# Gated delta layer with a ternary FFN: who copies the turned chunks, and where VectorE takes one set of statistics and one weight sum

## The edit

The copy of the second batch of turned chunks 1 and 2 out of PSUM goes from ScalarE to VectorE, where it stands behind the statistics of chunk 2 and between the two halves of chunk 3's normalisation. The statistics of chunk 5 go from behind the first state update to ahead of chunk 1's decay chain. The first weight sum goes from unit 4 of the first FFN group to unit 5.

```diff
+    SPLIT_T = (1, 2)
...
-        T_AT = {4: (3,), 6: (2,), 8: (4,), HT + 2: (1,)}
+        T_AT = {5: (3,), 6: (2,), 8: (4,), HT + 2: (1,)}
...
                 nc.scalar.activation(turned(c)[:, :, 0, :], tiles(t_bank(c, 0)[:, :]), ACT.Copy
                                      ).then_inc(xnT0_ready, 1)
+                if c in SPLIT_T:
+                    return
                 act.wait_ge(tile_T, 2 * c + 2)
...
-            def quick_apply(c):
-
-                for b in range(B):
+            def quick_apply(c, batches=range(B)):
+
+                for b in batches:
...
+            def evacuate_second(c):
+                if c > 1:
+                    dve.wait_ge(v_done, c - 1)
+                dve.wait_ge(tile_T, 2 * c + 2)
+                nc.vector.tensor_copy(turned(c)[:, :, 1, :], tiles(t_bank(c, 1)[:, :])).then_inc(xnT1_ready, 1)
...
             quick_apply(1)
             mean_var(2)
+            evacuate_second(1)
             quick_stats(3)
             apply(2)
             gates(0)
-            quick_apply(3)
+            quick_apply(3, (0,))
+            evacuate_second(2)
+            quick_apply(3, (1,))
             mean_var(4)
...
             apply(4)
+            mean_var(5)
             attn("chain0", 1)
             attn("chain1", 1)
             attn("state", 0)
-            mean_var(5)
             attn("masks", 1)
```

## The computation

```python
def step(S, inp):                       # gated delta rule, scanned over the tokens
    qt, kt, vt, bt, dt = inp
    kv = jnp.einsum('bk,bv->bkv', kt, vt)
    S = bt[:, :, None] * S + dt[:, :, None] * kv
    ot = jnp.einsum('bk,bkv->bv', qt, S)
    return (S, ot)
...
q, k, v = x @ Wq, x @ Wk, x @ Wv
beta, delta = sigmoid(x @ Wb + bb), softplus(x @ Wd + bd)
x = x + scan(step, ...)(layernorm(x)) @ Wo
...
def _quantize(w):
    gamma = jnp.mean(jnp.abs(w))
    return jnp.clip(jnp.round(w / (gamma + EPS)), -1.0, 1.0)
n = layernorm(x)
x = x + (sigmoid(n @ _quantize(w1).T) * (n @ _quantize(w2).T)) @ _quantize(w3).T
```

## The kernel as it stood

| what | value |
|---|---|
| median of 3 runs | 315.82 us (315.8 to 315.84) |
| the profiled execution, its own time | 315.67 us |
| its span in the trace | 313.7 us |
| TensorE matmul busy | 305.7 us, 97% |
| VectorE busy | 253.6 us, 81% |
| ScalarE busy | 187.2 us, 60% |
| GpSimd busy | 181.8 us, 58% |
| chain that ended last | TensorE 66%, GpSimd 12%, VectorE 12%, issue 4%, ScalarE 3%, DMA 2% |
| granted TensorE clock | full in all 40 slices |

### Its profile

The page is one execution under the profiler, slowest core; times in us unless marked ns, Lnnn a source line. Parts: engine busy times, 40 slices in busy tenths (PEclk is TensorE's granted clock), DMA queues, the critical chain, the costliest instruction groups (busy, mean ns, idle before and its releaser), DMA issues.

```text
span 313.7 us, 7357 instructions
## 1 busy us (share of the span) xinstructions
PE 305.7 (97%) x2604; PEld 217.6 (69%) x2604; DVE 253.6 (81%) x553; ACT 187.2 (60%) x416; POOL 181.8 (58%) x424
## 2 busy tenths in 40 slices
PE   7999999999999999979999999999999999999996
PEld 5989779864545444456887744778876448888885
DVE  6879899999979999996867879669677855459985
ACT  3687896888967462633666454347664405776450
POOL 7298335589990586997334897733477402655400
PEclk9999999999999999999999999999999999999999
DMA  7999900567783325710000039200000690000003
GB/s 191 371 390 393 404 32 2 78 123 115 122 120 67 69 33 120 151 68 0 3 3 1 2 62 206 102 2 2 3 2 0 95 240 36 3 2 0 3 0 134
DMA packets 55413, 29.43 MB, mean 94 GB/s; under 512 B 46801, under 2 KB 48337, under 8 KB 55377
## 3 DMA queue, kind: packets, MB, share of 16 engines
q1 hardware_dynamic: 55056, 28.97, 36.4%
q10 hardware_dynamic: 320, 0.00, 0.1%
HBM read 13.89 MB, written 4.19 MB: 58 GB/s over the span
## 4 chain that ended last, share of the span: by engine, by line
PE 66%; POOL 12%; DVE 12%; issue 4%; ACT 3%; DMA 2%; POOLq 0%; DVEq 0%; ACTq 0%
PE ffn L1870 21%; PE pd L1870 7%; PE pd L1785 6%; PE ffn L1785 6%; PE ffn L1587 6%; PE pd L1612 3%; PE lev L1678 3%; PE lev L1799 3%; POOL tot L615 2%; PE ffn L1575 2%; PE lev L1689 2%; DVE w_nat L1186 2%; DMA w12T<-q 2%; POOL tmk L619 2%; PE oc L1799 1%
## 5 line engine op out<-in xcount | busy, mean ns | idle before, releaser
L1870 PE MATMUL ffn<-w_nat,w12T 128*128 128x256 f16 x468 | 63.7, 273 | 2.1 <-DVE q L1436 2.0
L1870 PEld LDWEIGHTS ffn<-w_nat,w12T 128*128 128x128 f16 x468 | 44.7, 98 | 11.4 <-DVE q L1436 3.5
L694 POOL TENSOR_TENSOR xnT<-xnT,q 128x256 f32<-128x256 f32 x28 | 21.2, 758 | 40.7 <-DVE w_nat L1452 20.8
L1756 PE MATMUL ffn<-w_nat,w12T 128*128 128x512 f16 x176 | 39.3, 379 | 0.1
L1785 PE MATMUL ffn<-w3T,w_nat 128*128 128x512 f16 x176 | 38.6, 379 | 0.0
L1870 PE MATMUL ffn<-w_nat 128*128 128x256 f16 x216 | 32.4, 273 | 0.2 <-ACT w_nat L997 0.2
L1785 PEld LDWEIGHTS ffn<-w3T,w_nat 128*128 128x128 f16 x176 | 17.2, 98 | 20.7 <-issue 0.6
L1756 PEld LDWEIGHTS ffn<-w_nat,w12T 128*128 128x128 f16 x176 | 16.7, 98 | 20.7 <-issue 1.5
L1436 DVE SCALAR_TENSOR_TENSOR q<-ffn,w_nat 128x256 f32<-128x256 f32 x33 | 14.0, 423 | 16.9 <-PE ffn L1870 16.4
L1870 PE MATMUL pd<-w_nat 128*128 128x256 f16 x180 | 27.0, 273 | 0.0
L1587 PE MATMUL ffn<-xnT,w_proj 128*128 128x256 f32 x112 | 25.8, 384 | 0.4
(11 more groups left out here) (242 smaller groups left out, 717.0 us busy)
## 6 DMA issues: line engine op xcount, KB each, us to landing
x_sb<-in_L_attn_x_dram SPq DMA_DIRECT2D x16, 256.0 KB, 7.1
out_dram<-x_sb SPq DMA_DIRECT2D x15, 256.0 KB, 2.5
w_nat<-in_L_ffn_w_dram SPq DMA_DIRECT2D x2, 1536.0 KB, 12.9
w_nat<-in_L_ffn_w_dram SPq DMA_DIRECT2D x2, 1408.0 KB, 14.4
w_nat<-in_L_ffn_w_dram SPq DMA_DIRECT2D x2, 1280.0 KB, 13.6
w_proj<-in_L_attn_Wv_dram SPq DMA_DIRECT2D x1, 256.0 KB, 5.0
wo<-in_L_attn_Wo_dram SPq DMA_DIRECT2D x1, 256.0 KB, 13.7
out_dram<-x_sb SPq DMA_DIRECT2D x2, 128.0 KB, 1.7
```

What stands on the lines that cost most here:

```text
L694: nc.gpsimd.tensor_tensor(hid_f32(g, u)[:, HP:2 * HP], sig[:, u % 2, HP:2 * HP], up[:, u % 2, HP:2 * HP], ALU.mult).then_inc(pool_hid, 1)
L1756: done = nc.tensor.matmul(bank[n % 3][:, :], w12T[:, a * DT + t, u * P:(u + 1) * P], xT(g)[:, part, t, :], start=t == 0 and part == 0, sto ...
L1870: done = nc.tensor.matmul(out[:, 0:HP], weights[:, t, u * P:(u + 1) * P], tokens[:, part, t, :], start=first and t == 0 and part == 0, sto ...
```

## A guess before measuring

The prediction took TensorE, busy 97% of the span, as the bound. It summed 315.82 - 0.6 + 0.6 (copies) + 0.1 (later gates) + 0.6 (statistics) - 0.25 (mask copies) to about 316.2 us, range 315.5 to 316.7.

## On the chip

The kernel needs nearly the same time, 0.5% more.

| | before | after |
|---|---|---|
| median | 315.83 us (315.8 to 315.99, 4 executions) | 317.51 us (316.92 to 317.87, 4 executions) |
| ratio | | 1.005, 95% interval 1.0033 to 1.0068 |
| profiled execution: own time, span | 315.67, 313.7 us | 317.46, 314.2 us |

A forecast was written before the change was run, and what follows sets the result against it.

The forecast's parts named there:

- 0.1 us on top: Front stage, first score matmuls: a copy ahead of chunk 3's statistics makes VectorE's gates later, losing about 0.1 us.
- strongest way to the other side: Front stage: ScalarE hands over sooner, 0.6 us of earlier projections reach the FFN, 315.2 us; faster by over 0.2%: 0.15.
- mask copies behind them: After chunk 1's level matmuls: copies no longer stand behind chunk 5's statistics, giving back about 0.25 us.

## Looking back

### Why the prediction was wrong

**The measured 1.7 us (317.51 against 315.83 us) is not the work of the change.** It came from which executions fell into the two medians. All four of the changed kernel were lengthened by one of two disturbances, a low clock or a long time outside the traced span. Two had a mean granted clock of 0.995 and spans of 315.0 and 315.6 us; two had spans of 314.0 and 314.2 us but 3.9 and 3.3 us outside the span, against 1.97 us in the profiled execution of before. The four executions of the kernel before took 315.80 to 315.99 us, and every execution on record with a mean clock of 0.995, or with over 2.5 us outside its span, took 316.6 us or more, so none of them was disturbed. With 31 executions of the kernel before and 10 of the changed one, the medians were 316.15 and 316.41 us, ratio 0.9996, interval 0.9973 to 1.0019, which leaves no room for 0.5%; 12 of those 31 executions of the kernel before had one of the two disturbances. In executions with neither, the median spans were 314.0 us (before) and 314.1 us (changed).

**How much of it was luck.** 18 of 54 executions of the kernel before were disturbed on two occasions. At that rate four out of four would come about once in 80 times (an estimate that takes them as independent), so mere luck of the draw is a poor account, and what made the disturbed ones come together in the first four is not known. Of the next ten executions of the same kernel four were disturbed.

**Where the clock goes.** At the start of the second FFN group TensorE stands still for 1.65 us, waiting for VectorE, in the kernel before and in the changed one. In one trace, of the kernel with the weight sum moved alone, the granted clock then falls to 0.50 for 3.41 us; TensorE is 1.5 us later behind it, and 1.2 us later after a wait that the kernel before has and this one no longer needs. The mean of 0.995 over the span, which the other executions that paid for a low clock have too, fits one such stretch. With 12 extra matmuls, whose results nobody wants, put into that gap, so that TensorE stands for 0.35 us only, none of 24 executions had a low clock with a long span, against 14 of 54 of the plain kernel before; the changed kernel with this filler took 315.90 us and the kernel before with it 315.94 us. That the stand invites the fall is shown; why one execution has it and the next does not is open.

**The step that failed** is a term that the sum put at nothing: the disturbances of single executions. The prediction took 315.82 us, a median of three executions within 0.04 us, as the kernel's time, added only terms of the schedule to it and gave the outcome a range of 1.2 us. The same kernel spreads from 315.36 to 318.08 us over 31 executions: a low clock adds 1.2 to 1.4 us to its median span, and time outside the span 0.9 to 2.1 us. A slower median through a lower clock was not among its rivals, though the trace showed the 1.65 us stand. (Two slips are small: its own terms add up to 316.27 us, not 316.2, and put the level matmuls at 38.5 us, not 38.6.)

**The copies: right in mechanism.** It said the two z projections would start up to 0.30 us earlier each, and that the score matmuls, which wait for VectorE, would take it back with 0.1 us on top. With the copies moved alone the projections started 0.19 and 0.57 us earlier and the score matmuls at 32.68 us instead of 32.54, for VectorE's last score copy. The gain ended there. The 0.1 us on top is not shown: kernels whose instructions are unchanged up to that point have the score matmuls at 32.64 and 32.78 us. Its strongest way to the other side, that the 0.6 us of earlier projections would reach the FFN, did not happen.

**The statistics of chunk 5: right in mechanism, mis-sized.** It put the chain and the state update 0.6 us later, and TensorE's level matmuls with them. With this move alone the state update started 0.14 us later (37.31 against 37.17 us) and the level matmuls 0.08 us later (37.96 against 37.88 us): the chain started 0.41 us later, not 0.6, and its first multiplication took 0.39 us instead of 0.66. The mask copies behind them, forecast to give back 0.25 us, started at 39.32 instead of 39.39 us, while TensorE stayed 0.1 us late up to 108 us; the kernel's ratio was 1.0002, interval 0.9978 to 1.0026.

**The weight sum: nearly right, and its worth overlooked.** It said nothing would come of it, as TensorE has no wait in that group. In all four traces of kernels that have the move, TensorE loses a further 0.25 to 0.27 us between 100 and 115 us. The changed kernel regains 0.2 us between 169 and 205 us, but the kernel with the copies alone does so too, so this is not shown to be the move's own return. In the changed kernel VectorE writes the hidden tile of unit 8 at 108.91 to 109.59 us instead of from 108.25 us, and TensorE's unit 10, which needs that bank, starts at 109.74 instead of 109.27 us (0.39 us of this was there at 100 us already). VectorE starts the tile of unit 5 1.62 us earlier (91.75 against 93.37 us), but the subtraction behind it takes 1.32 us instead of 0.68, and the sum takes 1.65 us further on, so the tile of unit 6 starts 0.67 us later (99.53 against 98.86 us; 0.38 us of that was there earlier). Alone the move measured 0.9998, interval 0.9973 to 1.0022. In the old place the sum takes 1.70 to 2.35 us and VectorE idles 1.2 to 1.9 us ahead of it; in the new place it takes 1.6 us and waits for nothing. In one of the four traces with the old place the late sum went with a loss of 0.86 us on TensorE at full clock, in part as a wait for VectorE. How often that happens was not measured.

**The total.** The forecast of 0.4 us more, within 0.2%, was nearer to the change's own effect than the first measurement. Whether it is right was not resolved: the undisturbed spans give 0.1 us and the filled pair none, but the interval of the ratio reaches up to 1.0019, or 0.6 us. The two traces of the changed kernel have spans 0.3 and 0.5 us above the one of before, which at 313.7 us is shorter than the usual 314.0; up to 0.3 us of such a difference is scatter, as the traces with unchanged instructions show. Whether the change makes disturbed executions more frequent stays open: 8 of its 14 executions without the filler were disturbed, and 12 of 31 of the kernel before on the one occasion and 6 of 23 on the other. The stand before the clock's fall is 1.65 us in both kernels, which speaks against it.

What the 3 to 4 us outside the span are was not found: they lie before the first or behind the last instruction of the trace.

### What to carry to other kernels

Set a time beside the span and the mean granted clock of its own execution before explaining it: a loss that the aligned traces do not contain is not in the schedule, and four executions a side cannot establish 0.5% where one kernel alone spreads over 0.86%. Before a difference of 0.2 us between two traces is put down to an edit, compare traces in which nothing ahead of that point was edited; the distance between two events inside one trace scatters less. Time won on TensorE ahead of a point that waits for VectorE ends at that point; cost the next wait before the gain. A stand of 1.65 us on TensorE cost 1.1 to 1.6 us more in the clock behind it in a quarter of the executions here, so the longest stand is worth a look even where it seems paid for. The gain of filling it was small (ratio 0.9988, interval 0.9976 to 1.0), and a filler that leaves the result intact was not tried.

### What the runs showed of the hardware

- In the one trace that caught it, the granted clock fell to 0.50 for 3.41 us, although TensorE had matmuls again 1.29 us before the fall (141.46 against 142.75 us), with one more stand of 0.31 us at the fall itself.
- The first multiplication of a decay chain took 0.66 us on VectorE when it ran beside GpSimd's product (33.77 to 34.22 us, in the kernel before) and 0.39 us when it started after it. In the FFN it took 0.56 us when it started 0.29 us before the end of a GpSimd product (145.00 us, kernel before) and 0.42 us when it started after it (145.32 us, statistics moved alone). GpSimd's rows in the kernel before:

```profile
33.63 0.18 POOL L620 COPY tmk<-tot 128x1 f32<-128x1 f32 x1
33.77 0.45 POOL L624 TENSOR_TENSOR own<-store 128x128 f32<-128x128 f32 x1
```

  The Trainium skill (GPSIMD Engine Reference, "Specifications") says that GpSimd shares its SBUF interfaces with VectorE and that the two contend where a VectorE instruction has two SBUF inputs. This multiplication has two, and both pairs fit. They do not isolate the cause of the whole 0.27 us: each first multiplication of 0.65 us or more also follows idle time of VectorE, and the one at 74.51 us, beside two products of GpSimd, took 0.43 us.
- VectorE and ScalarE copy a turned chunk out of PSUM at about the same speed: 0.66 to 0.69 us against 0.59 to 0.60 us for 128x512 f32.
